# Mixture of experts: low up products paired in opposite row halves, with one mask row placed by DMA

### Which function is being tuned?

```python
gate_scores = x @ Wg + bg
_, idx = jax.lax.top_k(gate_scores, 2)
mask = jax.nn.one_hot(idx, 8, dtype=x.dtype).sum(axis=-2)
h = jax.nn.gelu(jnp.einsum('td,edh->teh', xf, W1) + b1[None], approximate=False)
y = jnp.einsum('teh,ehd->ted', h, W2) + b2[None]
out = jnp.einsum('ted,te->td', y, mf)
```

### Which lines change?

The low products take 64 rows of WL and K2 each: even experts rows 0 to 63, odd ones rows 64 to 127. The feature in the first row of each half is zero by the way the input is centred (as its weights are), so that row takes the mask of one expert and the -2^100. K2 now holds the high part in both halves, four times side by side, one for each pair of experts, and row 0 and row 64 of it get the masks of the four even and the four odd experts. The masks leave PSUM into a new tile MS, at rows 64 and up, and two DMA transfers take four rows of it each into the one row of K2. The bias of the up products moves to the gelu. The four high products of a group come first, then the four low ones; in the first group the gate scores of the next sequence lie between. The copy of the high part is two copies of 64 x 2048 instead of one of 64 x 512, one ahead of the gate work and one behind it. The product with the second bias takes rows 64 to 127 instead of 0 to 87. In the preparation, the low weights are written in four pieces and the -2^100 in two.

```diff
-        K2 = sb("K2", [P, 2, SEQ], F32R)
+        K2 = sb("K2", [P, 2, NEXP1 // 2, SEQ], F32R)
+        MS = sb("MS", [P, 2, SEQ], F32R)
...
+        def low_half(ap, h):
+            return ap.rearrange("p (e a n) -> p a e n", a=2, n=HID)[:, h, :, :]
...
+            def place_masks(i, par):
+                sp.wait_ge(f1.xh_ready, i + 1)
+                sp.wait_ge(f1.m2_ready, i + 1)
+                for h in range(2):
+                    a = D + h * (NEXP1 // 2)
+                    sp.dma_start(f32(K2[h * D:h * D + 1, par, :, :]),
+                                 f32(MS[a:a + NEXP1 // 2, par, :])).then_inc(f1.rows_in[par], 16)
             def store(i, par):
+                if has(i + 1):
+                    place_masks(i + 1, 1 - par)
                 sp.wait_ge(f1.h_done, i + 1)
...
+            place_masks(0, 0)
             sweep(sp, store)
...
+            pl.memset(f32(MS[:, :, :]), 0.0).then_inc(consts_set, 1)
...
-                sc_.activation(K2[D:D + 3 * NEXP1, par, :], bank[1][D:D + 3 * NEXP1, :],
+                sc_.activation(MS[D:D + 3 * NEXP1, par, :], bank[1][D:D + 3 * NEXP1, :],
                                ACT.Copy).then_inc(f1.m2_ready, 1)
...
-                sc_.activation(G[:, e, :], bank[UP[e % 4]][:, :], ACT.Gelu).then_inc(f1.gelu_ready, 1)
+                sc_.activation(G[:, e, :], bank[UP[e % 4]][:, :], ACT.Gelu,
+                               bias=w("b1t")[:, e:e + 1]).then_inc(f1.gelu_ready, 1)
...
-                v.tensor_scalar(MK[:, :, D:D + NEXP1], took[:, :, 0:NEXP1], TAKEN / 2, -1.0,
+                v.tensor_scalar(MK[:, :, D:D + NEXP1].rearrange("p t (b a) -> p t b a", b=2),
+                                took[:, :, 0:NEXP1].rearrange("p t (a b) -> p t b a", b=2), TAKEN / 2, -1.0,
                                 ALU.is_lt, ALU.mult).then_inc(gate_chain, 1)
...
-            def copy_xh(i, par, lane):
+            def copy_xh(i, par, lane, h):
                 dve.wait_ge(f1.x2_ready, i + 1)
                 if not known(i) or i >= 2:
-                    dve.wait_ge(f1.b2_ps, i - 1)
                     dve.wait_ge(f1.u_ps, i * NEXP1 - NEXP1)
-                v.tensor_copy(K2[0:D, par, :], f32(X2[high_rows(par), lane, :])).then_inc(f1.xh_ready, 1)
+                ins = v.tensor_copy(K2[h * D:h * D + D, par, :, :],
+                                    f32(X2[high_rows(par), lane, :]).unsqueeze(1).to_broadcast([D, NEXP1 // 2, SEQ]))
+                if h == 1:
+                    ins.then_inc(f1.xh_ready, 1)
             def first_gate():
-                copy_xh(0, 0, 0)
+                copy_xh(0, 0, 0, 0)
+                copy_xh(0, 0, 0, 1)
                 gate_sum(0)
...
                 if has(i + 1):
+                    copy_xh(i + 1, 1 - par, (lane + 1) % 4, 0)
                     gate_sum(i + 1)
-                    gate_sort(i + 1, lambda: copy_xh(i + 1, 1 - par, (lane + 1) % 4))
-                    gate_choose(i + 1, lambda: moments_on(f1, None, i + 5, 1 - par))
+                    gate_sort(i + 1, lambda: moments_on(f1, None, i + 5, 1 - par, range(2)))
+                    gate_choose(i + 1, lambda: moments_on(f1, None, i + 5, 1 - par, range(2, NT)))
                     gate_masks(i + 1)
+                    copy_xh(i + 1, 1 - par, (lane + 1) % 4, 1)
...
             def up(i, par, lane, e):
-                if e == 0:
-                    pe.wait_ge(f1.xh_ready, i + 1)
-                    pe.wait_ge(f1.m2_ready, i + 1)
...
                 mm(o, WH[:, a:a + HID], X2[:, lane, :], start=True, stop=False)
-                mm(o, WL[0:D + 2 * NEXP1, a:a + HID], K2[0:D + 2 * NEXP1, par, :], start=False, stop=True)\
-                    .then_inc(f1.u_ps, 1)
+            def up_low(i, par, e):
+                if e == 0:
+                    pe.wait_ge(f1.xh_ready, i + 1)
+                    pe.wait_ge(f1.rows_in[par], 16 * i + (32 - 16 * par))
+                rows = slice(e % 2 * D, e % 2 * D + D)
+                mm(bank[UP[e % 4]][:, :], WL[rows, e * HID:e * HID + HID], K2[rows, par, e // 2, :],
+                   start=False, stop=True).then_inc(f1.u_ps, 1)
             def down_bias(i, par):
...
-                rows = D + 3 * NEXP1
+                pe.wait_ge(f1.m2_ready, i + 1)
                 for h in range(2):
-                    last = mm(bank[5 + par][:, 0:HALF], BH[0:rows, h, :], K2[0:rows, par, h * HALF:(h + 1) * HALF],
+                    last = mm(bank[5 + par][:, 0:HALF], BH[D:P, h, :], MS[D:P, par, h * HALF:(h + 1) * HALF],
                               start=(h == 0), stop=False)
...
                     gate_scores(i + 1, (lane + 1) % 4)
+                for e in range(4):
+                    up_low(i, par, e)
...
                 for e in range(4, NEXP1):
                     up(i, par, lane, e)
+                for e in range(4, NEXP1):
+                    up_low(i, par, e)
                 down_bias(i, par)
```

More of the change, by code:

```diff
@@ L42 @@
 LOWER, FUSE, FUSED, NORM = 15, 17, 20, 14
-CONSTS = 10
-HIGHS, LOWS = 5, 6
+CONSTS = 11
+HIGHS, LOWS = 5, 8
 FIXED = 5
@@ L63 @@
          ("cq0", 1), ("ck0", 1), ("cq1", 1), ("ck1", 1), ("cv", 1),
-         ("c0", 2 * (D + 1)), ("b2", D), ("b2low", 1), ("w2", NEXP1 * D),
+         ("c0", 2 * (D + 1)), ("b2", D), ("b2low", 1), ("b1t", NEXP1), ("w2", NEXP1 * D),
          ("wo0", D), ("bo0", 1), ("ws", NLAY0 * WROW)]
@@ L132, in __init__ @@
         self.xh_ready = sem(f"{tag}_xh_ready")
+        self.rows_in = [sem(f"{tag}_rows_in0"), sem(f"{tag}_rows_in1")]
         self.g_ps = sem(f"{tag}_g_ps")
@@ L522, in _ @@
                 embed(i)
-            sc_.activation(WL[D:P, 0:WIDE].rearrange("p (e n) -> p e n", e=NEXP1),
-                           w("ident")[D:P, D:D + NEXP1].unsqueeze(2).to_broadcast([P - D, NEXP1, HID]),
-                           ACT.Copy, scale=-OFF).then_inc(high_set, 1)
             for i in range(EARLY + HIGHS + 2, NSEQ - 2):
                 embed(i)
+                if i == FUSE + 1:
+                    act.wait_ge(low_set, LOWS)
+                    for h in range(2):
+                        row = h * D
+                        sc_.activation(low_half(WL[row:row + 1, 0:WIDE], h),
+                                       w("ident")[row:row + 1, row:row + 1].unsqueeze(2)
+                                       .to_broadcast([1, NEXP1 // 2, HID]),
+                                       ACT.Copy, scale=-OFF).then_inc(high_set, 1)
                 if i >= NORM + 5 and (i - NORM - 5) % 3 == 0 and i <= NORM + 8:
@@ L738, in _, with moments @@
             blocks(PDX, bank[1][:, 0:P]).then_inc(pdx_ready, 1)
-            def moments(s, i, par):
-                for t in range(NT):
+            def moments(s, i, par, tiles=range(NT)):
+                for t in tiles:
                     ins = v.bn_stats(ST[:, par, t, :], H[:, bass.ds(i, 1), t, :].rearrange("p a d -> p (a d)"))
-                ins.then_inc(s.stats_ready, 1)
+                if tiles[-1] == NT - 1:
+                    ins.then_inc(s.stats_ready, 1)
             def moments_end(s, before, i, par):
@@ L778, in low_weights @@
                 dve.wait_ge(high_set, HIGHS)
-                lows = [(WL[0:D, 0:SEQ], bank[0][0:D, :], WH[0:D, 0:SEQ]),
-                        (WL[0:D, SEQ:WIDE], bank[1][0:D, :], WH[0:D, SEQ:WIDE]),
-                        (WL[:, WIDE:WIDE + HID], bank[5][:, 0:HID], WH[:, WIDE:WIDE + HID]),
+                lows = [(low_half(WL[h * D:h * D + D, b * SEQ:b * SEQ + SEQ], h),
+                         low_half(bank[b][h * D:h * D + D, :], h),
+                         low_half(WH[h * D:h * D + D, b * SEQ:b * SEQ + SEQ], h)) for b in range(2) for h in range(2)]
+                lows = lows + [(WL[:, WIDE:WIDE + HID], bank[5][:, 0:HID], WH[:, WIDE:WIDE + HID]),
                         (GHL[:, NEXP1:2 * NEXP1], bank[5][:, HID:HID + NEXP1], GHL[:, 0:NEXP1])]
@@ L799, in _, with moments_on @@
                     first_norms(a0, (i - NORM) // 3)
-            def moments_on(s, after, i, par):
+            def moments_on(s, after, i, par, tiles=range(NT)):
                 if has(i):
-                    moments(s, i, par)
+                    moments(s, i, par, tiles)
                 elif after is not None:
@@ L1218, in _ @@
                     turn(a0, 0, 0)
-            pe.wait_ge(high_set, HIGHS + 1)
+            pe.wait_ge(high_set, HIGHS + 2)
             def group(ap, g):
@@ L1444 @@
                               x["L1_ffn_Wg"]], 1))
-    put("wx", np.concatenate([x["L1_ffn_b1"].reshape(-1), x["L0_ffn_bi"], x["L1_ffn_bg"]])[None, :], D)
+    put("wx", np.concatenate([np.zeros(WIDE, np.float32), x["L0_ffn_bi"], x["L1_ffn_bg"]])[None, :], D)
+    put("b1t", x["L1_ffn_b1"].T)
     put("wo0", x["L0_ffn_Wo"].T)
```

### What did one profiled run look like?

How to read it: one execution, slowest core, us unless ns; L and a number is a source line. 1 busy time by engine, 2 the same in 40 slices (tenths; PEclk the granted TensorE clock), 3 DMA queues, 4 the chain that set the end, 5 groups by cost and what they waited for, 6 DMA issues and landing times.

```text
span 872.9 us, 21569 instructions
## 1 busy us (share of the span) xinstructions
PE 846.1 (97%) x6170; PEld 574.4 (66%) x6170; DVE 591.5 (68%) x2597; ACT 574.0 (66%) x1197; POOL 389.9 (45%) x539
## 2 busy tenths in 40 slices
PE   6899999999999999999999999899999999999998
PEld 4766666666667766666666666567777777777775
DVE  6868888888878989888888888833433434433321
ACT  2467777777766666577777777756666666666654
POOL 3434544454478888644444445432332332332300
PEclk9999999999999999999999999999999999999999
DMA  7100000000012222100000000000000000000000
GB/s 250 35 2 1 1 0 0 0 0 2 1 50 68 68 72 73 38 1 1 0 0 0 0 1 2 1 8 13 14 19 12 12 18 12 12 18 13 14 19 19
DMA packets 29190, 18.92 MB, mean 22 GB/s; under 512 B 18514, under 2 KB 28370, under 8 KB 29138
## 3 DMA queue, kind: packets, MB, share of 16 engines
q1 hardware_dynamic: 29138, 18.26, 7.8%
HBM read 13.99 MB, written 4.26 MB: 21 GB/s over the span
## 4 chain that ended last, share of the span: by engine, by line
PE 89%; DVE 6%; issue 2%; ACT 1%; DVEq 1%; POOL 0%; DMA 0%; ACTq 0%; SPq 0%
PE bank L1165 14%; PE bank L1351 14%; PE bank L1156 9%; PE bank L1331 7%; PE bank L1148 7%; PE bank L1332 7%; PE bank L1062 6%; PE bank L1087 5%; PE bank L1243 4%; PE bank L1104 2%; PE bank L1105 2%; PE bank L1094 2%; PE bank L1252 2%; PE bank L1133 1%; PE bank L1130 1%
## 5 line engine op out<-in xcount | busy, mean ns | idle before, releaser
L444 POOL TENSOR_TENSOR XS<-XN,XS 128x252 fp32r<-128x252 f32 x128 | 97.7, 763 | 225.7 <-ACT XS L487 225.7
L425 POOL TENSOR_TENSOR rstd<-VE,half 128x4 f32<-128x4 f32 x128 | 129.5, 1012 | 98.9 <-DVE VE L757 98.5
L587 ACT ACTIVATE PT<-bank 128x512 f32<-128x512 f32 x256 | 138.8, 596 | 21.5 <-PE bank L1156 21.5
L644 ACT ACTIVATE PT<-bank 128x512 f32<-128x512 f32 x256 | 132.3, 604 | 4.9 <-PE bank L1332 4.1
L437 POOL TENSOR_TENSOR XN<-XC,rstd 128x252 f32<-128x252 f32 x128 | 78.1, 610 | 116.1 <-PE bank L1165 116.0
L1165 PE MATMUL bank<-PT,XN 128*64 128x256 f32 x1024 | 126.0, 389 | 0.0
L1351 PE MATMUL bank<-PT,W 128*64 128x256 f32 x1024 | 124.4, 385 | 0.0
L534 ACT ACTIVATE X<-bank 128x512 fp32r<-128x512 f32 x128 | 76.5, 598 | 72.5 <-PE bank L1062 72.5
L556 ACT ACTIVATE OT<-bank 128x256 f32<-128x256 f32 x96 | 36.8, 384 | 118.9 <-PE bank L1165 68.5
L1331 PE MATMUL bank<-X,WH 128*128 128x512 f32 x256 | 107.3, 419 | 0.0
L1165 PEld LDWEIGHTS bank<-PT,XN 128*64 128x64 f32 x1024 | 68.3, 137 | 49.8 <-issue 22.2
(11 more groups left out here) (151 smaller groups left out, 1515.9 us busy)
## 6 DMA issues: line engine op xcount, KB each, us to landing
WR<-experts SPq DMA_DIRECT2D x64, 129.0 KB, 2.1
out<-H SPq DMA_DIRECT2D x32, 128.0 KB, 2.0
IDB<-ids_rows SPq DMA_DIRECT2D x6, 512.0 KB, 6.5
W<-pack SPq DMA_DIRECT2D x5, 252.5 KB, 3.6
PDB<-pos_rows SPq DMA_DIRECT2D x4, 128.0 KB, 3.1
W<-pack SPq DMA_DIRECT2D x1, 251.5 KB, 4.9
W<-pack SPq DMA_DIRECT2D x1, 160.0 KB, 2.4
W<-pack SPq DMA_DIRECT2D x1, 83.0 KB, 2.3
```

Of the source, the lines that this page charges most:

```text
L425: pl.tensor_tensor(rstd[:, par, :], VE[:, par, :], half[:, :], ALU.pow).then_inc(sigma_done, 1)
L444: pl.tensor_tensor(XS[:, par, :, b + 1:b + D], XN[:, lane, :, 1:D], f32(XS[:, par, :, a + 1:a + D]), ALU.subtract).then_inc(s.xs_ready, 1)
L587: sc_.activation(PT[:, par, kt, :], bank[SCORE[kt]][:, :], ACT.Exp, scale=SCALE).then_inc(s.e_ready, 1)
L644: sc_.activation(G[:, e, :], bank[UP[e % 4]][:, :], ACT.Gelu).then_inc(f1.gelu_ready, 1)
```

### How fast was the old version?

| | us |
|---|---|
| median of 3 executions | 876.09 |
| lowest, highest | 875.31, 877.72 |
| the profiled execution's own time | 874.76 |
| its span in the profile | 872.9 |
| PE busy | 846.1 (97%) |
| PEld busy | 574.4 (66%) |
| DVE busy | 591.5 (68%) |
| ACT busy | 574.0 (66%) |
| POOL busy | 389.9 (45%) |

### Did it help?

Change in run time: +3.0%.

| | before | after |
|---|---|---|
| median, us | 876.87 | 903.22 |
| ratio, 95% interval | 1 | 1.0303 (1.0279 to 1.0326) |
| profiled span, us | 872.9 | 900.4 |
| first to last high up product, us | 571.5 to 864.4 | 576.0 to 891.3 |
| one sequence in the mixture stage, us | 9.32 | 9.96 |

The kernel became 3.0% slower. (876.87 us is the median of four executions of the kernel before, the three of 876.09 us and one more.) The period of a sequence is the distance between the starts of the same matmuls, TensorE's four turns of the normalised sequence: before from 691.19 to 784.39 us over ten sequences, after from 694.29 to 793.91 us over ten.

A forecast was written before the change was run, and what follows sets the result against it. TensorE's matmul queue was taken to bound the mixture stage: 876.1 us, less 8 for pairs, plus 2.8 for the passage and 1.5 for late mask rows, about 872.5 us, range 866 to 881.

The forecast's parts named there:

- The gain of the pairs: TensorE, mixture stage: four pairs of low products save 0.55 us, less switch and bias-product charges, leaving 0.25 us a sequence.
- the arrival of the mask rows: Mixture stage: mask rows land about when the next sequence's low products want them; 0.05 us a sequence charged, 1.5 us.
- The transfers: Two mask transfers issued one behind the other; landing taken as 2.0 us, from a store.
- The new order: Mixture stage: the masks leave ScalarE about 0.2 us later in a period with the new order.
- The passage from attention: Before the first masks: two wide VectorE copies at up to 1.6 us each add 2.8 us, once.
- VectorE: Steady mixture stage: VectorE has room for its copies, some 7 us of work in 9.
- strongest way to the other side: Mixture stage: transfers 0.4 us longer, so the low-product, gelu, mask and transfer loop sets 9.45 us; 883 us; slower 0.30.

### Why was the prediction wrong?

The forecast was 872.5 us, a little faster than before; the kernel took 903.2 us against 876.9, outside the range that ended at 881.

- **Main cause.** The masks of the next sequence are now placed by DMA, and they go round a loop of waits: the low up products of experts 4 to 7, their gelus, the mask copy on ScalarE, two DMA transfers issued by SyncE, the low up products of the next sequence. The loop takes 9.96 us, TensorE's own work 8.92, so TensorE waits 1.04 us in each of 31 periods. With the masks copied two gelus earlier and placed by one transfer instead of two, nothing else changed, the wait was gone, the period 8.92 us and the kernel took 868.8 us, 0.7% below the kernel before. That shows both halves: the pairing, with all that came with it, was a gain of 0.40 us a sequence (9.32 to 8.92), and the wait turned it into a loss of 0.64.
- **The gain of the pairs: right, a little small.** The forecast took 0.55 us for four pairs, less 0.3 for changes between whole and half rows and for the bias product, 0.25 us a sequence. In the kernel without the wait the sixteen up products took 3.37 us instead of 3.92, the 0.55 of the forecast; the gate scores and the bias product took 0.17 us more, where 0.3 had been charged; and the whole period fell by 0.40. With all low products in the same rows, in a kernel otherwise equal (masks copied two gelus earlier in both), the period was 0.70 us longer in sequences in which neither kernel waits. The Trainium skill, page "TensorE: Matmul & The Clock Gate", section "Part 3: Packing small matmuls — row/col tiling", says that products in different row groups of the array run at the same time; these runs agree (four low products in 0.66 us in opposite halves, 1.12 us in the same).
- **The step that failed: the arrival of the mask rows.** The forecast let the mask copy end about 8.0 us into a period (7.2 + 0.59 + 0.2) and counted 2.0 us for the landing, so that the rows came at 10.0 us. The low products wanted them at 10.5 (9.1 + 1.4), which left half a microsecond of room; it charged 0.05 us a sequence for being late. In the trace the parts from the first high product to the end of the mask copy add up to 8.87 us when the low products do not wait: 1.54 for four high products and gate scores (from the kernel with the masks copied earlier and one transfer, which does not wait), 3.68 to the second group of low ones, 0.61 to its first gelu, 2.42 + 0.03 for the gelus, 0.59 for the copy. Another 2.62 us passed until the low products. That is 11.49 us, where TensorE was ready at 8.92 + 1.54 = 10.46: 1.03 us late. The arrival slipped by 1.5 us, three times the room. Three terms were wrong:
  - The transfers, 0.62 us: 2.62 us instead of 2.0. The size of a landing was taken from a single store. The second transfer landed 1.83 us after its own issue began, which is less; but that issue began 0.66 us after the first one, and SyncE spent 1.23 us on both. With both rows in one transfer of the same bytes the delay was 1.93 us and the kernel took 879.5 us.
  - The new order, 0.5 us. Putting four high products ahead of the low ones moves the first finished up product, and with it the gelus: those of the second group start 5.83 us into the period (1.54 + 3.68 + 0.61) instead of 5.12, 0.7 us later where 0.2 us had been counted. This one is read from the traces; no run put the order back.
  - The bias in the gelu, 0.35 us for four of them, was not counted at all. Without the bias in the gelu (and so in the result) the period was 0.36 us shorter and the kernel took 889.5 us. The Trainium skill, page "ScalarE: Activation LUTs", section "What ACT_TABLE_LOAD costs", says that a bias that is a per-row operand adds about 93 ns to an activation; here it was 84 ns (688 against 604 ns).
- **The passage from attention: right.** The forecast charged 2.8 us once for the two wide copies ahead of the first gate work; TensorE's idle time grew by 2.15 us and the products behind it, at the lower clock, took about 1.0 us more, and with the copies behind that work a kernel became 2.65 us faster (868.8 to 866.2 us).
- **VectorE: right.** The forecast said that its wide copies fit. They took 1.22 us each, less than the 1.6 counted, and with the masks copied earlier and placed by one transfer they ran beside a TensorE that was busy 249.71 of 250 us.
- **The danger was named and priced too low.** The forecast's strongest way to the other side was this very loop, with transfers 0.4 us longer, a period of 9.45 us and 883 us. By its own terms such transfers would still have been in time (10.4 against 10.5 us), so the 9.45 does not follow from them: the loop was named but not added up. It put one of the three terms in doubt, the transfers; the gelu and the order of the products had the other 0.85 us.

What stays open: before the passage from attention the changed kernel was 1.3 us later than the one before (the same pair of high score products starts at 564.27 us instead of 562.94). In the other kernels of this document, which have the changed kernel's code up to there, that pair starts between 563.16 and 566.00 us, so the 1.3 us are not shown to be an effect of the change; what moves it is not known. Of the gain without the bias in the gelu, 13.7 us, about 0.8 us is in neither the periods nor the end of the stage.

### What carries over to other kernels?

Before a transfer is put between two engines that hand work to each other each iteration, add up the whole loop from one use to the next, with each term from a row, and compare it with the period of the engine that bounds the stage: here a loop longer by 1.04 us cost 1.04 us in every iteration, and one that was shorter cost nothing. Then look for the next loop: when the first was cut, a second one, over the store, kept part of the wait. Terms of little cost elsewhere (84 ns of bias, a second issue, a store and loop steps that the issuing engine must do first) count in full on such a loop. When a change with a sound gain comes out slower, look for the wait that ends last there, and shorten that before giving up the change.

### What did the runs show of the hardware?

- SyncE spent 0.57 us (median) on each issue of a transfer of four rows into one row, and 0.39 us on the store of 128 KB. Two small transfers one behind the other landed about 0.7 us later than one of the same bytes.
- SyncE takes its steps in the order of its program: in the kernel with the masks copied earlier, masks ready at 732.15 us were issued at 732.97, behind a store (731.99 to 732.38) and 0.59 us of SyncE's own steps, its loop's among them. Sequences in that loop took 9.2 to 9.6 us there, those written out near the end 8.87.
- A VectorE copy of 64 x 2048 fp32 took 1.22 us, one of 64 x 512 took 0.42: four times the columns for less than three times the time.
- Behind the longer idle time at the passage TensorE ran slowly. The changed kernel, busy times by stretch, with the granted clock behind the five engines:

```profile
570.00:572.00 2.00, 1.59 (x10) 1.02 (x12) 1.36 (x13) 0.59 (x1) 0.00 (x0) 0.50 0.00 0
572.00:574.00 2.00, 2.00 (x14) 1.04 (x10) 0.00 (x0) 0.00 (x0) 0.00 (x0) 0.50 0.03 8
574.00:576.00 2.00, 1.52 (x9) 0.89 (x5) 0.00 (x0) 0.38 (x1) 1.19 (x2) 0.50 0.00 0
576.00:578.00 2.00, 1.50 (x9) 0.98 (x8) 1.60 (x4) 0.00 (x0) 0.96 (x2) 0.99 0.00 0
```

The clock granted was 0.50, that is 1.2 of 2.4 GHz, from 570 to 576 us, and nearly full (0.99) in the stretch behind it. TensorE had done nothing from 566 to 570 us (its idle time of 4.75 us ended at 570.40). Before the change, behind 2.60 us of idle time, the same view has 0.50 only from 568 to 570 us and 0.72 from 570 to 572. Sixteen products that take 1.95 us at the full clock took 3.68 us there, and 3.29 before the change. At the end of the stage the clock fell behind an idle time of 1.72 us too (0.50 from 888 to 890 us), while without the bias in the gelu, behind 1.36 us, it stayed at 1.00.
